# Between two graph layers: the last segment-sum passes and the node products of finished blocks woven together

## The edit

In passes 39 to 49 VectorE builds the one-hots, one instruction for all the tiles of one bucket in a group, in place of ScalarE's one Abs per tile and one Relu per group. `node_hot` has four slots in place of two, in all 50 passes. From pass 41 on, pass 41 + n also carries the statistics, normalisation, transposes, products and stores of block n: TensorE takes a block's transposes and products between the groups, the last two products in the next pass. Products go to banks 2 and 3 and are evicted to `row_out` (in `coef_mem`). The radial preparation of the first weights moves on VectorE to after pass 39, on ScalarE to after the node work. The other branch of `flag`, which doesn't run here, keeps its order.

```diff
-        node_hot = gmem[:, 0:2 * 6 * P].rearrange("p (s i x) -> p s i x", s=2, i=6)
+        node_hot = gmem[:, 0:4 * 6 * P].rearrange("p (s i x) -> p s i x", s=4, i=6)
+        row_out = coef_mem[:, 0:SLOTS * D].rearrange("p (b x) -> p b x", b=SLOTS)
...
+        TAIL = PASSES - SC_PASSES
+        BLK0 = TAIL + 1
+        def hots_free(g):
+            return [-2, -1, 0, -3][g] if g < 4 else g - 3
+        def half(b, m):
+            return (b * DB + m) % 2
...
 # SyncE
+            def store_row(k, m):
+                sp.wait_ge(node_ev, k * DB + (NT + m + 1 + LEAD))
+                sp.dma_start(xtab[bass.ds(k * (DB * P) + m * P, P), :], row_out[:, m, :]).then_inc(st_tab[m], 16)
...
-                with sp.Fori(PASSES - SC_PASSES + 1, SC * SC_PASSES) as p:
+                def tail_pass(p, loads=True, now=True, late=True):
+                    for m in (3, 4):
+                        if late:
+                            store_row(p - (BLK0 + 2), m)
                     for k in range(BPP):
-                        bucket(p, k)
+                        if loads:
+                            bucket(p + 1, k)
+                        if now and k >= 2:
+                            store_row(p - (BLK0 + 1), k - 2)
...
 # ScalarE
+            def node_block(k, b, late=True):
+                root(k, b)
+                for m in (3, 4):
+                    if late:
+                        evict(k - 1, 1 - b, m)
+                hold(act)
+                act.wait_ge(blk_ok, k + 1)
+                norm(k, b, 0)
+                norm(k, b, 1)
+                for m in range(DB):
+                    turned_copy(k, b, m)
+                    if m + 2 < DB:
+                        norm(k, b, m + 2)
+                    if 1 <= m < 4:
+                        evict(k, b, m - 1)
...
-                with act.Fori(PASSES - SC_PASSES, SC * SC_PASSES) as p:
-                    for g in range(7):
-                        bucket_hots(p, g)
+                node_blocks()
...
 # VectorE
+                def tail_hots(p, g):
+                    tiles = group_tiles(g)
+                    for k, jj in tiles:
+                        if jj == 0:
+                            dve.wait_ge(bkt_in[k], p * 16 + 16)
+                    dve.wait_ge(F["group_mm"], p * 7 + (hots_free(g) + LEAD))
+                    for k in sorted({u for u, _ in tiles}):
+                        at = [i for i, (u, _) in enumerate(tiles) if u == k]
+                        j0, n = tiles[at[0]][1], len(at)
+                        last = V.scalar_tensor_tensor(node_hot[:, g % 4, at[0]:at[0] + n, :], mbuf[:, k, j0:j0 + n, P:P + 1].to_broadcast([P, n, P]), -1.0,
+                                                      iota[:, :].unsqueeze(1).to_broadcast([P, n, P]), ALU.mult, ALU.is_equal)
+                    last.then_inc(F["tail_hot_ok"], 1)
+                def tail_pass(p, t0, prev=None, b=0):
+                    tail_hots(p, 0)
+                    tail_hots(p, 1)
+                    if prev is not None:
+                        dve.wait_ge(F["agg_ok"], p * BPP + LEAD)
+                        moments(prev, b)
+                    tail_hots(p, 2)
+                    add_bucket(t0, p, 0)
+                    if prev is not None:
+                        scales(prev, b)
+                    tail_hots(p, 3)
+                    add_bucket(t0 + 1, p, 1)
+                    tail_hots(p, 4)
+                    add_bucket(t0 + 2, p, 2)
+                    tail_hots(p, 5)
+                    tail_hots(p, 6)
+                    add_bucket(t0 + 3, p, 3)
+                    add_bucket(t0 + 4, p, 4)
...
 # TensorE
+            def node_part(k, b, g):
+                if g == 3:
+                    turn_row1(k, b, 0)
+                    turn_row1(k, b, 1)
+                if g > 3:
+                    row_product(k, b, g - 4)
+                    turn_row1(k, b, g - 2)
+            def late_part(k, b, g):
+                if g < 2:
+                    row_product(k, b, g + 3)
...
+                def tail_pass(p, k=None, b=0, late=True):
                     for g in range(7):
-                        group(p, g)
+                        group(p, g, True)
+                        if k is not None:
+                            if late:
+                                late_part(k - 1, 1 - b, g)
+                            node_part(k, b, g)
```

More of the change, by code:

```diff
@@ L247, in build @@
         acc_used, x_done = sem("acc_used"), sem("x_done")
-        blk = [sem(f"blk{n}") for n in range(5)]
+        blk = sem("blk")
         blk_var, blk_root, blk_ok = sem("blk_var"), sem("blk_root"), sem("blk_ok")
@@ L276, in build @@
             K[f"f{k}"] = K[f"g{k}"] = {n: sem(f"{n}_l{k}") for names in v.values() for n in names.split()}
-        FAST = {"dve": "two_ok three_ok tot_ok base_ok place_ok row_ok carry_ok start_ok agg_ok", "pe": "group_mm", "act": "gap_ok node_hot_ok"}
+        FAST = {"dve": "two_ok three_ok tot_ok base_ok place_ok row_ok carry_ok start_ok agg_ok tail_hot_ok", "pe": "group_mm", "act": "gap_ok node_hot_ok"}
         K["f0"] = K["f0"] | {n: sem(f"{n}_f0") for names in FAST.values() for n in names.split()}
@@ L487, in _ @@
                 for k in range(BPP):
-                    bucket(PASSES - SC_PASSES, k)
+                    bucket(TAIL, k)
                 for i in range(TPS):
                     sp.wait_ge(sent[i], 16 * TPS * (STEPS // TPS - (i == TPS - 1)))
-                with sp.Fori(PASSES - SC_PASSES + 1, SC * SC_PASSES) as p:
+                def tail_pass(p, loads=True, now=True, late=True):
+                    for m in (3, 4):
+                        if late:
+                            store_row(p - (BLK0 + 2), m)
                     for k in range(BPP):
-                        bucket(p, k)
+                        if loads:
+                            bucket(p + 1, k)
+                        if now and k >= 2:
+                            store_row(p - (BLK0 + 1), k - 2)
+                tail_pass(TAIL, True, False, False)
+                tail_pass(BLK0, True, False, False)
+                tail_pass(BLK0 + 1, True, True, False)
+                with sp.Fori(BLK0 + 2, SC * SC_PASSES - 1) as p:
+                    tail_pass(p)
+                tail_pass(SC * SC_PASSES - 1, False)
+                tail_pass(SC * SC_PASSES, False)
+                tail_pass(SC * SC_PASSES + 1, False, False)
             with sp.Else():
@@ L518, in _ @@
                                      acc0[r][k * (DB * P):(k + 1) * (DB * P), :].rearrange("(t p) d -> p t d", p=P)).then_inc(ld_acc[b], 16)
[L519 to L528, removed]
+                with sp.Fori(0, NT // DB) as k:
+                    for m in range(DB):
+                        store_row(k, m)
             sp.wait_ge(layer0_x, 1)
@@ L770, in _ @@
                     nc.scalar.mul(node_out[:, m % SLOTS, :], bank[4 + m % 2][:, :], dinv[:, bass.ds(t * (2 * SLOTS) + m, 1)]).then_inc(node_ev, 1)
[L772 to L814, removed]
@@ new lines, in root, with norm @@
+            def root(k, b):
+                r = slice(b * DB, (b + 1) * DB)
+                act.wait_ge(blk_var, k + 1)
+                nc.scalar.activation(rstd[:, r], rstd[:, r], ACT.Sqrt).then_inc(blk_root, 1)
+            def norm(k, b, m):
+                n, i = k * DB + m, b * DB + m
+                hold(act)
+                act.wait_ge(h_turned, n + (LEAD - 1))
+                nc.scalar.activation(hrow[:, half(b, m), :], xn[:, bass.ds(n, 1), :].rearrange("p o d -> p (o d)"), ACT.Relu,
+                                     bias=nbias[:, i:i + 1], scale=rstd[:, i:i + 1]).then_inc(h_done, 1)
@@ new lines, in turned_copy, with evict @@
+            def turned_copy(k, b, m):
+                act.wait_ge(node_mm, k * DB + (m + NT - 1 + LEAD))
+                act.wait_ge(h_turned, k * DB + (m + 1 + LEAD))
+                C(hrowT[:, half(b, m), :], bank[6 + half(b, m)][:, 0:P]).then_inc(hT_out, 1)
+            def evict(k, b, m):
+                act.wait_ge(node_mm, k * DB + (NT + m + 1 + LEAD))
+                act.wait_ge(st_tab[m], k * 16 + 16 * (NT // SLOTS + LEAD))
+                C(row_out[:, m, :], bank[2 + half(b, m)][:, 0:D]).then_inc(node_ev, 1)
@@ L816, in unit_roots, with node_blocks @@
+            def node_blocks():
+                node_block(0, 0, False)
+                with act.Fori(0, NT // DB // 2 - 1) as t:
+                    for b in (1, 0):
+                        node_block(t * 2 + (2 - b), b)
+                node_block(NT // DB - 1, 1)
+                for m in (3, 4):
+                    evict(NT // DB - 1, 1, m)
             def unit_roots(j):
@@ L827, in bucket_hots @@
                         act.wait_ge(bkt_in[k], p * 16 + 16)
-                    act.wait_ge(F["group_mm"], p * 7 + (max(g - 1, 0) + LEAD))
+                    act.wait_ge(F["group_mm"], p * 7 + (hots_free(g) + LEAD))
                     for i, (k, j) in enumerate(group_tiles(g)):
```

(135 more changed lines are left out.)

## The computation

```python
h = relu(layernorm(x))
# layer 0: row = src, col = dst; a segment sum over src
out = segment_sum(msg(h[dst], edge_type) * norm[:, None], src, n)
x = x + out
# between the layers: per node
h = relu(layernorm(x))
xs = h[:, :32] @ W_up0 / 32 ** 0.5                     # and W_up1 for the three vector parts
xv = einsum('nmc,mk->nkc', v, W_up1) / 32 ** 0.5
# layer 1: radial MLP per edge, gathers of xs and xv by src, a segment sum over dst
x = x + layer1(xs[src], xv[src], edge_attr, edge_weight, src, dst)
```

## The kernel as it stood

| what | value |
|---|---|
| time, median of 3 (lowest, highest) | 4750.12 us (4748.16, 4753.13) |
| profiled execution, its own time | 4718.42 us |
| its span | 4716.6 us |
| busy: PE, PEld, DVE, ACT, POOL | 70%, 47%, 62%, 40%, 65% |
| mean granted TensorE clock | 0.843 |
| last group of pass 39 ends on TensorE | 2329.07 us |
| last load of a bucket issued | 2513.5 us |
| first block statistics begin on VectorE | 2535.89 us |
| one addition of a bank to `xn` (L1243, 128 columns), ns | 351 |
| SyncE's chain of remaining weight loads (L443, L534) ends | 2670.1 us |

### Its profile

One profiled execution on the slowest core, in us unless ns is written; L12 is line 12 of the kernel. 1 busy time (PEld: TensorE's weight loads), 2 busy tenths in 40 slices (PEclk: granted clock), 3 DMA queues, 4 the chain that ended last, 5 costly groups with the idle time before them and its releaser, 6 DMA issues. The chain is left out here.

```text
span 4716.6 us, 85042 instructions
## 1 busy us (share of the span) xinstructions
PE 3318.5 (70%) x19280; PEld 2225.1 (47%) x19408; DVE 2944.6 (62%) x10829; ACT 1866.4 (40%) x4263; POOL 3082.7 (65%) x3172
## 2 busy tenths in 40 slices
PE   6965556666666666666667487777777777778777
PEld 5823335555555555555555244344433444334445
DVE  8846667777777777777402266666666666666663
ACT  1331115555555555555787132222222222222222
POOL 3027777777777777777500377777777777777773
PEclk7576657887888777877886699999999999999998
DMA  8244446666666555555542422222222222222224
GB/s 287 101 171 157 148 154 228 216 214 221 227 224 215 184 191 192 186 180 189 175 142 72 78 58 58 57 58 58 58 58 58 58 58 58 58 58 58 58 58 107
DMA packets 329778, 611.97 MB, mean 130 GB/s; under 512 B 78099, under 2 KB 185923, under 8 KB 329731
## 3 DMA queue, kind: packets, MB, share of 16 engines
q1 hardware_dynamic: 229010, 399.20, 26.2%
q0 software_dynamic: 100720, 212.29, 15.1%
HBM read 393.11 MB, written 218.09 MB: 130 GB/s over the span
## 5 line engine op out<-in xcount | busy, mean ns | idle before, releaser
L580 POOL DMA_INDIRECT gmem<-xtab,gidx x1568 | 1517.8, 968 | 808.3 <-issue 745.7
L665 POOL DMA_INDIRECT slots<-msg,sidx x1564 | 1521.3, 973 | 643.2 <-issue 444.9
L830 ACT ACTIVATE gmem<-iota,arena 128x128 f32<-128x128 f32 x2000 | 621.4, 390 | 283.9 <-DMA arena<-slots 262.8
L1583 PE MATMUL bank<-arena,gmem 128*128 128x128 f32 x4000 | 661.1, 327 | 83.0 <-ACT gmem L835 80.8
L1147 DVE TENSOR_TENSOR coef_mem<-gmem,st_edge 128x384 f32<-128x384 f32 x392 | 222.4, 567 | 756.4 <-DMA gmem<-xtab,gidx 756.4
L1583 PEld LDWEIGHTS bank<-arena,gmem 128*128 128x128 f32 x4000 | 591.7, 232 | 102.7 <-ACT gmem L835 49.1
L1593 PE MATMUL bank<-coef_mem 128*128 128x128 f32 x3136 | 538.7, 327 | 73.5 <-DMA coef_mem<-ytab 62.6
L845 ACT COPY msg<-bank 128x512 f32<-128x512 f32 x392 | 227.1, 579 | 800.1 <-PE bank L1593 476.6
L1232 DVE TENSOR_REDUCE dupd<-rk 128x4 f32<-128x200 f32 x393 | 201.3, 512 | 533.0 <-DMA slots<-msg,sidx 519.6
L1593 PEld LDWEIGHTS bank<-coef_mem 128*128 128x128 f32 x3136 | 489.7, 238 | 81.2 <-issue 75.8
L1671 PE MATMUL bank<-coef_mem 128*32 128x256 f32 x3136 | 507.8, 403 | 0.0
(11 more groups left out here) (208 smaller groups left out, 5205.6 us busy)
## 6 DMA issues: line engine op xcount, KB each, us to landing
arena<-slots SPq DMA_DIRECT2D x250, 544.0 KB
arena<-tyb SPq DMA_DIRECT2D x99, 512.0 KB
arena<-dlb SPq DMA_DIRECT2D x99, 512.0 KB
slots<-zero SPq DMA_DIRECT2D x30, 1360.0 KB
coef_mem<-ytab SPq DMA_DIRECT2D x392, 64.0 KB
gmem<-xtab,gidx POOLq DMA_INDIRECT x1568
slots<-msg,sidx POOLq DMA_INDIRECT x1564
slots<-zero SPq DMA_DIRECT2D x1, 13328.0 KB, 38.5
```

The costliest lines, as they stand in the source:

```text
L580: pool.indirect_dma_start(gat[:, s % slots, i, :], None, tab, IX(ap=gidx[:, s % RING, i:i + 1], axis=0)).then_inc(got[k][s % slots], 16)
L665: pool.indirect_dma_start(slots, IX(ap=sidx[:, q % TPS, i:i + 1], axis=0), msg_out[:, q % TPS, i, :], None).then_inc(sent[q % TPS], 16)
L830: last = nc.scalar.activation(node_hot[:, g % 2, i, :], iota[:, :], ACT.Abs, bias=mbuf[:, k, j, P:P + 1])
L1583: last = T.matmul(bank[4 + k % 2][:, k // 2 * P:(k // 2 + 1) * P], node_hot[:, g % 2, i, :], mbuf[:, k, j, 0:P], start=(j == 0), stop=(j = ...
```

## A guess before measuring

It took TensorE to set the pace of the late passes: ten passes of 18 us are 180, plus 8 for the last block, 188 us in place of 270, so 4750 - 82 = 4668 us, range 4644 to 4704.

## Timing with the edit

Change in run time: -3.7%.

The changed kernel takes 4577.92 us (median of 4; 4576.40 to 4580.60) against 4751.62 us before (4748.16 to 4765.13): a ratio of 0.9627, 95% interval 0.9611 to 0.9643, 174 us less. The forecast was 4668 us with 4644 to 4704 as its range: the direction was right, the gain more than twice as large.

The account below looks back on a forecast made before the run.

Parts of the forecast that it names:

- What paced the stretch: Late sum passes before the change: paced by ScalarE, whose one-hots take some 19 us of a 20.8 us pass.
- The prices on VectorE: One-hots of a late pass on VectorE: 5,120 columns in ten instructions at about 1 ns a column, about 7.3 us.
- All of it comes through to the end: From the last row store to the kernel's end: the whole 82 us saved between the layers shortens the total time.
- The length of a late pass, 18 us: Late passes after the change: TensorE sets the pace, 16.3 us of work plus some 2 us at each boundary.
- The clock: TensorE in the late passes: granted 0.84 as before, which raises 13.7 us a pass to 16.3.
- The work: TensorE at full clock in a late pass: 10.7 us of sums plus 3 of node products, 13.7 us.
- The waiting: Each late pass boundary: one-hots wait behind the sums on VectorE, some 2 us.
- a higher clock as a possibility: TensorE in the late passes: denser work could hold the clock higher, which gives 4650 us in all.
- The 71 us of weight loads that follow start at the last row store as before: Between the layers: 71 us of weight loads, and layer 1 behind them, still start at the last row store.
- The strongest way to no gain, a clock at half throughout: Late passes: TensorE at half clock takes 26.5 us a pass, 265 + 10 us in all, time about 4755 us.

## Looking back

### Why the prediction was right in direction and wrong in size

The main cause of the measured gain, half of it: the late sum passes were paced by ScalarE, which needed two kinds of instruction for a one-hot, and with VectorE building them (in four slots in place of two) they run at TensorE's pace at full clock. With that alone in the kernel before, the time fell from 4745 to 4659 us (86 us), and a pass from 20.5 to 11.76 us. Weaving the node work into the passes gave another 44 us (4659 to 4615 with the wait for the late weights left where it was), and moving that wait from pass 0 of layer 1 to before pass 7 gave 45 us more in the changed kernel. That 86, 44 and 45 make the whole is no proof, since each is the step from one kernel to the next; the independent one is the moved wait as the only change in the kernel before, 40 us (4745 to 4705), which agrees with 45 within the intervals of some 10 us.

- **What paced the stretch: right.** ScalarE's 1.85 + 0.93 us for six tiles set the pace before: its own work was 18.2 us of a pass. The forecast's 20.8 us a pass is a slip for 20.7 ((2536 - 2329)/10); from start to start it is 20.5.

- **The prices on VectorE: right.** The forecast had 7.3 us a pass for the one-hots. Measured are 952 ns for 768 columns and 817, 688, 551 and 417 for 640, 512, 384 and 256, which makes 6.9 us a pass. The Trainium skill ("VectorE: DVE Perf Modes", the section on the TRN2 errata) gives (N + 151)/0.96 ns for a float32 `tensor_tensor` add; as an estimate for this other two-operand operation at N = 768 that would be 957, and the trace agrees with 952.

- **"All of it comes through to the end": right for the passes.** Layer 1's first gather moved with the last row store, from 2601.4 to 2469.5 us.

- **The length of a late pass, 18 us: wrong, it is 13.1.** This is the term that was mis-sized, and ten passes make it 49 us. Three numbers went into it, 13.7 us of work for TensorE, raised to 16.3 by the clock, and 2 us of waiting.
  - The clock is 2.6 us of the miss. The 0.84 of the profile before was carried over, but it is a mean of two levels (over these passes 0.82): 1.00 for most of a pass, and 0.50 for the 24 matmuls at its start (5.57 us), before which TensorE had waited 3.00 us for one-hots. With VectorE making the one-hots no wait of TensorE from 2343 us to the last pass is over 1.8 us, and 1.00 was granted throughout, with the woven products and without them. The forecast named a higher clock as a possibility, with 4650 us, and so knew the sign but not the size.
  - The work is 2.3 us of it. The node work was added at 3 us a block, which is half of what its instructions took at the lower clock when it stood alone; among the sums it adds 1.6 us to what TensorE is busy (11.4 against 9.8 us a pass). The sums themselves take 9.8, not 10.7.
  - The waiting is 1.7 us a pass, not 2. A whole pass grows by the node work from 11.76 to 13.1 us.

  On the clock the Trainium skill ("TensorE: Matmul & The Clock Gate", "Part 1: The HAM clock gate") says that the half rate is the default and that activity releases it. By that rule the denser passes would run at 2.4 GHz, and the trace agrees: 1.00 in the passes. In the node work that stands alone (2550 to 2600 us of the kernel before) 0.50 was granted although the profile has TensorE busy for 43 of 50 us, as much as in the passes at 1.00 (42 of 50); why the clock stays low there isn't shown.

- **"The 71 us of weight loads that follow start at the last row store as before", and layer 1 behind them: wrong, and the second half of the miss.** The loads do still start there and take 76 us, but the start of layer 1 no longer waits for them; what is left is one store of a sum that SyncE issues behind them, which holds ScalarE for 11.5 us and GpSimd's gathers for 4.6. The prediction treated the wait of 51.8 us as fixed and overlooked that the change moves it. The radial weights of passes 0 to 7 are loaded at the start of the program; only pass 7 prepares those of pass 8, so the early wait protected nothing. With the wait put back into the changed kernel VectorE stood for 55.5 us, GpSimd's gathers for 53.5, and the kernel took 0.9721 of the time before in place of 0.9627, which is 45 us.

- **The strongest way to no gain, a clock at half throughout:** nothing of it was seen.

Added up: 82 us forecast, 49 for the pass, 45 for the wait make 176, against 174 measured.

What stays open is why one execution of the kernel before, the profiled one, had a gather every 1.271 us where every other trace has 1.29 to 1.30, and what keeps the clock at 0.50 in the node work that stands alone.

### What to carry to other kernels

When a stage is about to change its pace-setter, read the clock of the old profile in short stretches before carrying it over: here a mean of 0.84 hid 1.00 and 0.50, and the half clock stood behind waits that the change removes. When work is woven into another stage, price it by what it adds there; here a block of node work took 5.6 us alone and lengthened a pass by 1.4. And look at every wait that follows the stretch in question for what it protects: a wait that stood seven passes before its data are used cost 40 to 45 us, a quarter of the whole gain, and moving it took five lines. Then look at what else queues behind the same loads: the stores of layer 1's sums did, and one of them held ScalarE for 11.5 us.

### What the runs showed that was not expected

GpSimd's indirect gathers of 128 rows come at a steady pace that isn't the same in every execution: 1.271 us each in one trace (787 in 1000 us), 1.289, 1.292, 1.297 and 1.297 in the four others. In 1,568 gathers that is 28 to 41 us, more than the weights of many changes, so a profiled execution may differ from the timed median by as much (33 us here) while the rest of it is the same.

The 32 late weight loads kept SyncE for 65 to 76 us in the five traces, 2.0 to 2.4 us each, while loads of the buckets were issued in 0.33 us each. In the changed kernel the weights themselves are needed in pass 7 only, but the stores of layer 1's sums are issued by SyncE behind them: the third sum waited 11.5 us for its buffer, TensorE 12.0 behind it, and GpSimd's gathers stopped for 4.6. Issuing some of the loads after these stores wasn't tried.
